# A graph network's edge stage: gathered rows are added by VectorE instead of by TensorE's identity matmul

## The edit

The matmul with the identity is gone: TensorE writes only `cmb` times `w3` to `bank2`. VectorE adds the ring's tile to each quarter of `bank2` and writes `whole` in SBUF, and ScalarE's relus read `whole`. The waits for the gather and the register load of the ring slots move from TensorE to VectorE. In VectorE's order the additions of a round stand behind the accumulator steps of the round before and ahead of the round's positions. TensorE may write `bank2` again when VectorE has read it.

```diff
+        whole = oht[:, 1, :, :]
+        whole_ready = sem("whole_ready")
 # ScalarE, hidden
-                act.wait_ge(pre_ready, v)
-                pre = pb[2][:, :].rearrange("p (u c) -> p u c", u=U)
+                act.wait_ge(whole_ready, v)
+                act.sem_inc(act_tick, 1)
+                pre = whole
 # TensorE
-            def hidden(i, r, gathered):
+            def hidden(i, r, very_first):
                 v = i * R + r + 1
-                at = four(pe, gs_row, i * W + r * U, RG - 1)
-                if gathered:
-                    pe.wait_ge(gat[r], 16 * U * (i + 1))
-                    pe.sem_inc(pe_tick, 1)
                 pe.wait_ge(ld_ea[r], 16 * U * (i + 1))
                 pe.sem_inc(pe_tick, 1)
                 pe.wait_ge(cmb_ready, v)
                 pe.sem_inc(pe_tick, 1)
+                if not very_first:
+                    pe.wait_ge(whole_ready, v - 1)
+                    pe.sem_inc(pe_tick, 1)
                 for u in range(U):
-                    p = pb[2][:, u * P:(u + 1) * P]
-                    nc.tensor.matmul(p, ident[:, :], ring[:, bass.ds(at[u], 1), :].rearrange("p a c -> p (a c)"), start=True, stop=False)
-                    ins = nc.tensor.matmul(p, cmb[:, r, u, :], w3[:, :], start=False, stop=True)
+                    ins = nc.tensor.matmul(pb[2][:, u * P:(u + 1) * P], cmb[:, r, u, :], w3[:, :], start=True, stop=True)
                 ins.then_inc(pre_ready, 1)
 # VectorE
+            def add_t2(i, r, first, gathered):
+                v = i * R + r + 1
+                at = four(dve, gs_row, i * W + r * U, RG - 1)
+                if gathered:
+                    dve.wait_ge(gat[r], 16 * U * (i + 1))
+                    dve.sem_inc(dve_tick, 1)
+                if not (first and r == 0):
+                    dve.wait_ge(relu_ready, v - 1)
+                    dve.sem_inc(dve_tick, 1)
+                dve.wait_ge(pre_ready, v)
+                for u in range(U):
+                    ins = nc.vector.tensor_tensor(whole[:, u, :], pb[2][:, u * P:(u + 1) * P], ring[:, bass.ds(at[u], 1), :].rearrange("p a c -> p (a c)"), ALU.add)
+                ins.then_inc(whole_ready, 1)
 
-            def edges(i, first, last):
+            def edges(i, first, last, gathered=True):
                 chain.n, chain.base = FRONT, i * per
                 for r in range(R):
+                    add_t2(i, r, first, gathered)
                     positions(i, r, first)
                     ahead = (i, r + 2) if r < R - 2 else None if last else (i + 1, r + 2 - R)
                     add_and_prepare(i, r, first, ahead)
```

More of the change, by code:

```diff
@@ L951, in sums, with edges @@
                 ins.then_inc(sum_ready, 1)
-            def edges(i, first, last, gathered=True):
+            def edges(i, first, last):
                 for r in range(R):
-                    hidden(i, r, gathered)
+                    hidden(i, r, first and r == 0)
                     if r < R - 1:
@@ L969, in _ @@
             edges(0, True, False)
-            with pe.Fori(1, NTW) as i:
+            with pe.Fori(1, NI - 1) as i:
                 edges(i, False, False)
-            with pe.Fori(NTW, NI - 1) as i:
-                edges(i, False, False, False)
-            edges(NI - 1, False, True, False)
+            edges(NI - 1, False, True)
             def sum_records(i, first, last):
@@ L1287, in _ @@
             assert FRONT == 16
-            rounds(dve, edges)
+            edges(0, True, False)
+            with dve.Fori(1, NTW) as i:
+                edges(i, False, False)
+            with dve.Fori(NTW, NI - 1) as i:
+                edges(i, False, False, False)
+            edges(NI - 1, False, True, False)
             schain = Chain(dve, dve_s)
```

## The program it belongs to

```python
h = relu(layernorm(x))
# flow network, both directions of each edge
fwd = concat([h[dst], h[src], edge_attr]);  bwd = concat([h[src], h[dst], edge_attr])
f = relu(concat([fwd, bwd], 0) @ Wf1 + bf1) @ Wf2 + bf2
total = segment_sum(f, concat([dst, src]), 12500)
x = x + relu(total @ Wn1 + bn1) @ Wn2 + bn2
# neighbour sum
h = relu(layernorm(x))
return x + segment_sum(h[dst], src, 12500)
```

## Baseline

| | |
|---|---|
| Median of three runs | 7295.48 us (7292.99 to 7304.49) |
| Profiled execution | 7320.15 us, span 7318.5 us |
| Busy over the span | PE 4421.1 us (60%), DVE 3204.7 (44%), ACT 1353.9 (18%), POOL 5185.1 (71%) |
| Chain that ended last | POOL 57%, issue 26%, DVE 6%, PE 5% |
| PE idle before L921, on DMA into the ring | 1256.8 us in all |
| 2000 to 3000 us | PE busy 671.96, DVE 451.38, POOL 762.58; PE clock 0.69 |
| 4240 to 4280 us (scatters only) | PE busy 32.97, DVE 30.77, ACT 15.60, POOL 26.34; PE clock 0.91 |
| 4440 to 5100 us (records by source) | PE busy 610.44, DVE 432.60; PE clock 0.50 |

### Profiler output for the unedited kernel

The page is one execution under the profiler, slowest core; times in us unless marked ns, Lnnn a source line. Parts: engine busy times, 40 slices in busy tenths (PEclk is TensorE's granted clock), DMA queues, the critical chain, the costliest instruction groups (busy, mean ns, idle before and its releaser), DMA issues.

```text
span 7318.5 us, 126454 instructions
## 1 busy us (share of the span) xinstructions
PE 4421.1 (60%) x23195; PEld 3991.2 (55%) x23196; DVE 3204.7 (44%) x15355; ACT 1353.9 (18%) x4288; POOL 5185.1 (71%) x5767
## 2 busy tenths in 40 slices
PE   3666666666666666666676679999633333333334
PEld 2555565555655556555565578888533333333334
DVE  5444444444444444444444466666423222222223
ACT  2222222222222222222222234343100000000000
POOL 1777777777777777777777766666277777777774
PEclk8767766677666776666766685555555555555555
DMA  4122222212222212212121123333111111111111
GB/s 149 41 46 43 43 43 43 43 43 43 42 43 43 43 42 42 42 42 42 42 42 42 41 42 72 72 70 71 17 14 14 14 14 14 14 14 14 14 14 18
DMA packets 1109383, 290.37 MB, mean 40 GB/s; under 512 B 992782, under 2 KB 1058701, under 8 KB 1108518
## 3 DMA queue, kind: packets, MB, share of 16 engines
q1 hardware_dynamic: 954950, 91.76, 10.2%
q0 software_dynamic: 153824, 183.68, 9.5%
q10 hardware_dynamic: 384, 12.94, 0.5%
HBM read 223.49 MB, written 82.32 MB: 42 GB/s over the span
## 4 chain that ended last, share of the span: by engine, by line
POOL 57%; issue 26%; DVE 6%; PE 5%; DVEq 2%; DMA 1%; SPq 1%; ACT 0%; POOLq 0%; ACTq 0%
POOL records L620 21%; POOL ring L674 19%; POOL ring L610 17%; DVE acc L1236 4%; PE bank L1042 1%; DVEq L330 1%; DVE ohd L1305 1%; DVE oht L1305 1%; SPq L369 1%; DVEq L1236 1%; PE bank L1012 1%; DMA ring<-h_rows,didx 0%; PE bank L921 0%; PE bank L922 0%; PE bank L828 0%
## 5 line engine op out<-in xcount | busy, mean ns | idle before, releaser
L620 POOL DMA_INDIRECT records<-rec,pos x1664 | 1650.1, 992 | 552.3 <-issue 534.3
L674 POOL DMA_INDIRECT ring<-h_rows,didx x1568 | 1489.7, 950 | 605.1 <-issue 475.1
L610 POOL DMA_INDIRECT ring<-t_rows,sidx x1568 | 1518.0, 968 | 482.3 <-issue 474.6
L921 PE MATMUL bank<-ring,ident 128*128 x3328 | 1091.9, 431 | 1256.8 <-DMA ring<-t_rows,sidx 1251.2
L921 PEld LDWEIGHTS bank<-ring,ident 128*128 128x128 f32 x3328 | 867.0, 319 | 1312.0 <-issue 1311.8
L1042 PE MATMUL bank<-ring,ohd 128*128 x1664 | 376.1, 402 | 1315.5 <-DMA ring<-h_rows,didx 1315.5
L1042 PEld LDWEIGHTS bank<-ring,ohd 128*128 128x128 f32 x1664 | 362.9, 330 | 1328.3 <-issue 1328.2
L1245 DVE TENSOR_TENSOR prod<-bank,q_row 128x392 f32<-128x392 f32 x416 | 235.7, 567 | 1912.0 <-PE bank L937 1911.5
L922 PE MATMUL bank<-w,cmb 113*128 113x128 f32 x3328 | 1021.3, 409 | 0.0
L1236 DVE TENSOR_TENSOR acc<-acc,bank 128x65 f32 x3328 | 732.6, 220 | 512.9 <-issue 256.6
L1236 DVE TENSOR_TENSOR xs<-xs,bank 128x32 f32 x1664 | 304.2, 183 | 1423.1 <-PE bank L1042 1411.0
(11 more groups left out here) (209 smaller groups left out, 6511.9 us busy)
## 6 DMA issues: line engine op xcount, KB each, us to landing
ring<-records SPq DMA_DIRECT2D x104, 536.0 KB, 4.2
rec_i<-by_d_sd SPq DMA_DIRECT2D x1664, 1.0 KB
cmb<-by_d_ea SPq DMA_DIRECT2D x1664, 8.0 KB
records<-rec,pos POOLq DMA_INDIRECT x1664
ring<-t_rows,sidx POOLq DMA_INDIRECT x1568
ring<-h_rows,didx POOLq DMA_INDIRECT x1568
by_d_ea<-in_ea ACTq DMA_DIRECT2D x8, 1579.0 KB, 25.3
t_rows<-cmb SPq DMA_DIRECT2D x26, 256.0 KB, 2.2
```

Of the source, the lines that this page charges most:

```text
L610: nc.gpsimd.indirect_dma_start(out=ring[:, m * W + r * U + u, :], out_offset=None, in_=t2_rows, in_offset=bass.IndirectOffsetOnAxis(ap=sid ...
L620: nc.gpsimd.indirect_dma_start(out=records, out_offset=bass.IndirectOffsetOnAxis(ap=pos[:, r, u:u + 1].bitcast(U32), axis=0), in_=rec[:, r ...
L674: nc.gpsimd.indirect_dma_start(out=h2g[:, w * W + t, :], out_offset=None, in_=h2_rows, in_offset=bass.IndirectOffsetOnAxis(ap=didx[:, k, t ...
L921: nc.tensor.matmul(p, ident[:, :], ring[:, bass.ds(at[u], 1), :].rearrange("p a c -> p (a c)"), start=True, stop=False)
```

## Measured

New time over old: 1.0077, so slower.

The changed kernel took 7359.04 us (median of 10 runs, 7349.78 to 7380.33), the kernel before 7307.86 (10 runs over the same chips). The medians are 51.2 us apart; the ratio, worked out over the same chips, is 1.0077, 95% interval [1.0063, 1.009], which is about 56 us slower. The profiled execution took 7360.37 us, span 7358.7.

The account below looks back on a forecast made before the run. GpSimd was taken to pace the 392 gathering rounds, dependent work the last 24. There 1.8 us more, 24 times, made 43 us; less 3 at the last gather, 40, giving 7,336 us, range 7,305 to 7,370.

Parts of the forecast that it names:

- the right side: Whole kernel: slower by over 0.2%, chance 0.78; within 0.2% 0.14; faster by over 0.2% 0.08.
- the rounds without gathers: Last 24 rounds, which only scatter: 1.8 us more each, 43 us in all, set by the dependent work.
- Gathering rounds keep their length: 392 rounds that gather t2 rows: GpSimd sets the pace at 10.4 us a round, so their length stays.
- 3 us gained at the last gather: At the last gather: having the relu earlier gains some 3 us there, and nothing in the other gathering rounds.
- A round without gathers takes 7.7 us: Each of the last 24 rounds: 7.4 us of dependent work plus about 0.3, against 5.88 before.
- relu to the next accumulator step: Scatter-only round, relu start through transposed one-hot, expansion and sums until VectorE sees the sums: 3.43 us.
- the four steps: Scatter-only round, VectorE's accumulator steps from the first to the end of the fourth: 2.81 us.
- register load and hand-over: Scatter-only round, added on the path with VectorE's additions: 0.3 us.
- the loop's turn: Scatter-only round, added after the 7.4 us of dependent work: about 0.3 us.
- The additions themselves: Scatter-only round, VectorE's four 128-column additions in a pipeline, behind the accumulator steps: 0.9 us.
- The strongest way to the other side: Stage after the edges, at half clock: lighter edge stage might allow more clock; 10% of that stage gives about 7,265 us.

## Afterwards

### Why the prediction came out on the right side and fell short in size

The forecast was 7,336 us, 40 us slower, in a range of 7,305 to 7,370; the kernel took 7359.04, 51 us above the median of the kernel before (ratio 1.0077 [1.0063, 1.009], about 56 us). The place and the kind of the loss were foreseen, its size was not: the rounds without gathers lost 73.7 us instead of 43. That the two traces differ by just 40.2 us is luck, for 33.5 us of gains elsewhere, all but 3 of them not in the forecast, stand against this loss.

**The main cause.** In the last 24 rounds of the edge stage, in which GpSimd scatters but gathers nothing, the dependent work sets the pace. Before, TensorE folded the gathered rows in while VectorE did its four accumulator steps; now the additions stand behind those steps in VectorE's program, and relu waits for them. From the first sums after the last gather to the last scatter, the stretch spoken of below, it took 219.7 us in place of 146.0. With the identity matmul put back in these 24 rounds alone, the additions staying on VectorE in the other 392, the kernel took 7295.63 us, 0.9982 of the kernel before. With the same additions moved between the second and the third accumulator step the stretch took 176.3 us, 43.4 less, and the ratio to the kernel before was 1.003 in place of 1.0077. TensorE's lower granted clock has a part of its own, 22 us of the stretch, told below.

**Gathering rounds keep their length: held.** GpSimd's gathers and scatters follow each other with 0.30 us between them in both kernels; first scatter to last gather took 3998.3 us before and 3988.7 after. VectorE's additions (368 us over all rounds) cost nothing there, and TensorE's freed time brought nothing. The 10 us less come with shorter issues on GpSimd: 1643.5 us against 1650.1 for all scatters, 1515.4 against 1518.0 for all gathers.

**3 us gained at the last gather: held.** From the issue of the last gather to the first sums 12.05 us before, 8.53 after.

**A round without gathers takes 7.7 us: wrong in size, 9.03.** The sum was relu to the next accumulator step, the four steps, register load and hand-over, the additions, and the loop's turn. Its form was right, three of its terms were too small:
- relu to the next accumulator step was taken over as 3.43 us from a round at a granted clock of 0.91 to 0.96. It took 4.33, for the clock fell to 0.54 to 0.59 and the eight sum matmuls took 1.94 us instead of 1.08. This is the largest miss, 0.9 us a round. With TensorE's idle time filled by matmuls whose result nothing uses, the clock was 0.91 again, the sums 1.08 us, and the stretch took 197.5 us, 22.2 less. The Trainium skill, "TensorE: Matmul & The Clock Gate", section "What's actually happening", says that the throttled clock is the default and that activity releases it. The filled rounds agree (0.91 in place of 0.59); the stage after the edges doesn't, where TensorE was busy 614.80 of 660 us at a clock of 0.50, and the measurement decides.
- register load and hand-over were put at 0.3 us and took 0.65 (0.53 of issue and 0.12).
- the four steps took 3.03 us instead of 2.81.

The additions themselves, estimated at 0.9 us, took 0.88, and the loop's turn, put at 0.3, was 0.14: this round took 8.89 and the mean is 9.03. In all 1.3 us a round were missed, 24 times: 32 us. What hid part of this from the total was not in the forecast: the edge stage began 5 us earlier in the profiled execution (it begins between 186.7 and 191.9 us in all eight traces), its gathering part was 10 us shorter, and the unchanged stages behind it 15 us shorter.

**The strongest way to the other side: the clock had a part, with the other sign.** It was named as a possible gain in the stage after the edges. That stage kept 0.50 in both kernels, and where the clock did move, it fell: from 0.70 to 0.56 in the gathering rounds (200 to 4180 us), where it cost nothing, and from 0.91 to 0.59 in the 40 us from 4240, where it did. That less work on an engine that already waits would lower its clock was the step left out. With four matmuls a round added on TensorE, as many as the change took away, the clock was 0.68 in the gathering rounds, but only 0.70 in those 40 us, where the rounds with their waits stayed long.

**What stays open.** With the additions ahead of all four steps a round took 9.10 us, no less than 9.03, since the destination one-hot, for which TensorE's transposes wait, then stood behind them; so it isn't "as early as possible" that pays. (That kernel took 7406.51 us, 47 more than the changed one, but by longer gathers and not by these rounds, as told below.) The place in VectorE's order (43 us) and the clock (22 us, read from the trace alone: the whole time with the filling matmuls, ratio 1.007, can't be told from 1.0077) overlap: together they gave back 52 of 73.7 us, with filling matmuls that were themselves in the way. How the remaining 21 us divide between the additions' own 0.88 us a round (21 us in 24 rounds) and that filler was not separated.

### What to carry to other kernels

Work moved from the busy engine to an idle one is free only where the stage waits for something else; look for the stretches in which the bound changes (here 24 of 416 rounds) and redo the sum there, with the moved work placed in the new engine's program order and not in its idle share. Place it behind what other engines wait for and ahead of what nobody does: the same four additions cost 43 us more in the stretch behind the last accumulator step than behind the second. And take durations of matmuls at the clock that the new rhythm will have: an engine that loses work and gains waits can become slower at what is left.

### What the runs showed of the hardware

**The busy share doesn't tell the granted clock.** In the 40 us from 4240 TensorE was busy 27.59 us at a clock of 0.59 in the changed kernel, and 27.78 us at 0.91 with the filling matmuls: the same recorded busy time, with 138 and 202 matmul records in it, since a matmul lasts longer at the low clock. With the additions moved between the second and the third step, and in the stage after the edges of the changed kernel, it was busier than that at a lower clock:

```profile
4240.00:4280.00 40.00, 31.52 (x162) 25.95 (x160) 30.07 (x139) 13.88 (x36) 20.53 (x21) 0.54 0.11 22
```

```profile
4440.00:5100.00 660.00, 614.80 (x2753) 594.94 (x2753) 425.92 (x2150) 265.54 (x1380) 426.27 (x775) 0.50 0.35 72
```

What sets the clock was not found out. Filling came at no price in the rounds: 8.11 us instead of 9.03.

**Short VectorE instructions end with GpSimd's issue.** In the timeline of the changed kernel:

```profile
4304.84 0.98 POOL L622 DMA_INDIRECT records<-rec,pos  x1 [0.30 <-issue]
...
4305.36 0.45 DVE L1218 TENSOR_SCALAR small<-small 128x4 f32<-128x4 f32 x1
4305.43 0.39 DVE L1219 TENSOR_SCALAR small<-sblk 128x4 f32<-128x4 int32 x1
4305.50 0.32 DVE L1234 TENSOR_TENSOR acc<-acc,bank 128x65 f32 x1
```

Three instructions that else take 0.16, 0.16 and 0.22 us end at 4305.81 to 4305.82, where the scatter ends (4305.82). The third of them is the third accumulator step, which so ends 0.1 us late, and the small instructions behind it start 0.1 us late: the 0.2 us by which the four steps took longer. It is no single case: the cast that opens VectorE's work on a one-hot (L1206) ended within 0.025 us of the end of a GpSimd issue in 375 of 416 rounds of the changed kernel and took 0.27 us in the median, against none of 416 and 0.165 us before.

**It also works the other way, and there it costs.** In the run with the additions ahead of all four steps:

```profile
3032.95 1.11 POOL L612 DMA_INDIRECT ring<-t_rows,sidx  x1 [0.30 <-issue]
...
3033.88 0.16 DVE L1249 TENSOR_TENSOR pos<-small 128x4 int32<-128x4 f32 x1
...
3034.37 0.95 POOL L612 DMA_INDIRECT ring<-t_rows,sidx  x1 [0.30 <-DVE pos L1249]
```

The third gather of a round, else 0.95 us, ends as VectorE's small addition ends. 218 gathers of this kernel took over 1.05 us, and 212 of them ended within 0.06 us of such an addition; in the changed kernel 2 took so long. All gathers together took 1551.6 us instead of 1515.4, on the path, and this is most of the 42 us by which that kernel's gathering rounds ended later. The Trainium skill, "SBUF — State Buffer", section "Who interferes with whom", says that VectorE and GpSimd share a pair of ports: in VectorE's two-port forms, which `cast` and `tensor_scalar` can enter, whoever issues first has the pair for the whole instruction and the other is blocked, and a VectorE instruction with two SBUF inputs contends with a GpSimd instruction that reads SBUF. The first trace agrees in time: the two `tensor_scalar` instructions, issued behind the scatter, end with it. In the second the addition has two SBUF inputs, but it keeps its 0.16 us, and the gather, issued 0.93 us before it, is the one that ends late; so the trace agrees that the two meet, and not on who gives way. No run here took the overlap away to prove the cause.

**Unchanged stages moved too.** From the last scatter to the end of the span it took 2970.2 us before, 2954.9 after the change, and between 2937.6 and 2967.5 in the six experiments. No edit touched these stages, and the cause wasn't tried; differences of the whole time below some 15 us are best read from the stage itself.
